# Products on the identity matrix in eight of TensorE's waits, in an attention and mixture-of-experts layer

## The chip, the cores and the metric

One core of a Trainium2 chip runs the whole layer as one program. The metric is the device time of one execution in microseconds (us), as the median of several runs.

## The reference

Four sequences of 512 tokens, width 512. Each token attends to the 64 keys that an indexer ranks highest; then a shared expert and the best 4 of 16 routed experts follow.

```python
mod = (silu(c) @ wmod).reshape(4, 6, 1, 512)            # sa, ca, ga, sb, cb, gb
h = layernorm(x) * (1 + ca) + sa
qi = hadamard((h @ wq_idx).reshape(B, S, 16, 128)); ki = hadamard(h @ wk_idx)
I = einsum('bth,bhts->bts', h @ w_iw, relu(einsum('bthd,bsd->bhts', qi, ki)))
idx = top_k(where(causal, I, -1e30), 64)
p = softmax(scores of q with the 64 chosen keys)        # 16 heads of 128
x = x + ga * ((p @ v_sel).reshape(B, S, 2048) @ wo)
h = layernorm(x) * (1 + cb) + sb
w, e = top_k(softmax(h @ gate_w.T), 4)                  # of 16 experts
x = x + gb * (shared_expert(h) * sigmoid(h @ sgate_w.T) + sum of w * expert_e(h))
```

## The kernel before

Two blocks run one after the other: attention, then the experts. Every float32 operand is split into two float16 parts and each product is three matmuls (`PASSES`), so TensorE's instruction stream is one long list of float16 matmuls with a few float32 transposes. In the attention block TensorE first transposes batch 0, computes the modulation, the keys and values (`kv`) and then the indexer of batch 0 alone; after that each stage `ph` runs the indexer of batch `bi` together with the attention of batch `bi - 1`, head by head (`body`), and ends in the output projection. The last stage has attention alone, and the last LayerNorm is transposed at its end. In the expert block TensorE runs the router, the shared expert in four blocks of tokens, and the routed experts in between. Each engine follows its own program and waits on semaphores: a head's logits wait until ScalarE and VectorE have split its projected queries (`qi_lo`), the router until VectorE has split the gate's weights (`g_lo`).

Of the kernel before, what the change touches and what calls it, by code (L numbers as in the profile page):

```python
# [15 lines left out]
F16 = mybir.dt.float16  # L16
# [6 lines left out]
P = 128  # L23
B, S, D = 4, 512, 512
KT = D // P
# [38 lines left out]
def W(eng, sem, val):  # L64

    if isinstance(val, int) and val <= 0:
        return
    eng.wait_ge(sem, val)


def attention_block(nc, io, shared):
    x, wqi_d, wki_d, wiw_d, wq_d, wk_d, wv_d, wo_d, ct_d, wmod_d = io
    x2_d, g_d, modS, ident, eps_t, wide, xs_d = shared

    with ExitStack() as ctx:
# [3 lines left out]
        def pb(name):  # L79
            return ctx.enter_context(nc.psum_tensor(name, [P, 512], F32))  # L80

        def sem(name):
            return ctx.enter_context(nc.semaphore(name))
# [7 lines left out]
        def small(i, part, kt):  # L91
            if i < 3:
                return wsm[:, part, (i * KT + kt) * HD:(i * KT + kt + 1) * HD]
            a = 3 * KT * HD + kt * H
            return wsm[:, part, a:a + H]
# [48 lines left out]
        OB = pb("OB")  # L144
        COLB = [SC[0], SC[1]]
        MODB = {2: PT, 5: OB}
        LNB = [LG[0], LG[1], PJ[0], PJ[1]]
        LNB1 = [SC[0], SC[1], PT, OB]
        VB, IB, KIB, KB = PJ[0], PJ[1], LG[0], LG[1]
        WB = [SC[0], SC[1], PT, OB]  # L150
# [5 lines left out]
        s = {n: sem("a_" + n) for n in names}  # L156
# [36 lines left out]
        def tok(t):  # L193
            return slice(t * P, (t + 1) * P)
# [29 lines left out]
        LNS = 2 * B  # L224
# [4 lines left out]
        def ln_in(m):  # L229

            return xt if m < LNS - 1 else xr
# [30 lines left out]
        def late(h):  # L262

            return not (isinstance(h, int) and h < 2)
# [598 lines left out]
        def _(pe):  # L863
            def three(out, pairs, start=True, stop=True, order=PASSES):

                n = len(pairs) * len(order)
                i = 0
                for lhsT, rhs in pairs:
                    for a, b in order:
                        ins = pe.matmul(out, lhsT(a), rhs(b), start=start and i == 0, stop=stop and i == n - 1)  # L870
                        i += 1
                return ins

            def modulation(first):

                for i in range(2) if first else range(2, 4):
                    pe.wait_ge(wm_in[ORDER[i]], 16)
                    for n in range(KT):
                        c = (i % 2 * KT + n) * B
                        for k in range(KT):  # L880
                            ins = pe.matmul(COLB[i // 2][:, c:c + B], wm_a[:, i, k, tok(n)], scT[:, k * B:(k + 1) * B],
                                            start=(k == 0), stop=(k == KT - 1))
                ins.then_inc(s["mod_mm"], 1)
                for i in () if first else range(4, 6):
                    m = ORDER[i]
                    pe.wait_ge(wm_in[m], 16)
                    for k in range(KT):
                        ins = pe.matmul(MODB[m][0:B, :], scT[:, k * B:(k + 1) * B], wm_a[:, i - 4, k, :], start=(k == 0), stop=(k == KT - 1))
                    ins.then_inc(s["mod_mm"], 1)

            def ln_transpose(m, done):

                pe.wait_ge(s["xn_ok"], TT * (m + 1))
                if m == 1:
                    pe.wait_ge(s["mod_ok"], 1)
                elif m:
                    W(pe, s["relu_ok"], 4 * H * min(m, B))
                    W(pe, s["q_lo"], H * done)
                if m > B:
                    pe.wait_ge(s["ln_aff"], KT * m)  # L900
                for k in range(KT):
                    for t in range(TT):
                        ins = pe.transpose((LNB1 if m == 1 else LNB)[k][:, tok(t)], ln_in(m)[:, t, tok(k)], ident[:])
                    ins.then_inc(s["lnT_mm"], 1)

            def kv(b):
                hh = hT[:, b % 2]
                pe.wait_ge(s["ln_lo"], KT * (b + 1))
                pe.wait_ge(s["w_lo"], 1)
                for i, bank, n in ((2, VB, HD), (3, IB, H)):  # L910
                    for t in range(TT):
                        ins = three(bank[:, t * n:(t + 1) * n],
                                    [((lambda a, t=t, k=k: hh[:, a, k, tok(t)]), (lambda c, i=i, k=k: small(i, c, k)))
                                     for k in range(KT)])
                    ins.then_inc(s["kv_mm"], 1)
                for i, bank in enumerate((KIB, KB)):
                    three(bank[:], [((lambda a, i=i, k=k: small(i, a, k)), (lambda c, k=k: hh[:, c, k, :]))
                                    for k in range(KT)]).then_inc(s["kv_mm"], 1)
# [5 lines left out]
            def logit(gi, t, q):  # L924
                n = 4 * gi + t
                if t == 0:
                    pe.wait_ge(s["qi_lo"], gi + 1)
                W(pe, s["relu_ok"], n - 1)
                three(LG[t % 2][:, 0:(t + 1) * P],
                      [((lambda a: q[:, a, tok(t)]), (lambda c: kiT[:, c, 0:(t + 1) * P]))]).then_inc(s["logit_mm"], 1)  # L930
# [18 lines left out]
                logit(h, 3, q)  # L949

            pe.wait_ge(s["ident_ok"], 1)
            ln_transpose(0, 0)
            pe.wait_ge(s["sc_ok"], 1)
            modulation(True)
            kv(0)
            pe.wait_ge(s["w_lo"], 5)
            pe.wait_ge(s["iw_ok"], 1)
# [7 lines left out]
            for ph in range(1, B + 1):  # L965
                bi, bs = ph, ph - 1
# [33 lines left out]
                def body(h, u, bi=bi, bs=bs, pv=pv, q_project=q_project, scores=scores):  # L1000
                    gi, gs = H * bi + h, H * bs + h
                    if isinstance(h, int) and h == 0:
                        if bi == 1:
                            pe.wait_ge(s["w_lo"], 9)
                        pe.wait_ge(s["iw_ok"], bi + 1)
                    project(PJ[0], wqi, h, hT[:, bi % 2]).then_inc(s["qi_mm"], 1)
                    q_project(h)
                    if isinstance(h, int) and h == 0:
                        pe.wait_ge(s["kv_lo"], 3 * bi + 3)
                    logit(gi, 0, qiT)  # L1010
                    logit(gi, 1, qiT)
                    if late(h):
                        pv(3, gs - 2, u)
                    logit(gi, 2, qiT)
                    if late(h):
                        pv(2, gs - 2, u)
                    logit(gi, 3, qiT)
                    if late(h):
                        pv(1, gs - 2, u)
                        pv(0, gs - 2, u)  # L1020
                    scores(h)
# [53 lines left out]
                if ph + 1 == B:  # L1075
                    pe.wait_ge(s["ln_aff"], KT * (ph + 3))
            ln_transpose(LNS - 1, B)


def ffn_block(nc, io, shared):  # L1080
    w13s_d, w2s_d, w13e_d, w2e_d, gate_d, out_d = io
    x2_d, g_d, modS, ident, eps_t, hT, xs_d, ys_d = shared

    with ExitStack() as ctx:
# [3 lines left out]
        def sem(name):  # L1088
            return ctx.enter_context(nc.semaphore(name))
# [55 lines left out]
        bk = [ctx.enter_context(nc.psum_tensor(f"fb{i}", [P, 512], F32)) for i in range(8)]  # L1145
# [9 lines left out]
        s = {n: sem("f_" + n) for n in names}  # L1155
# [620 lines left out]

        @block.tensor
        def _(pe):
            pe.wait_ge(s["g_lo"], 1)

            def router():
                for n in range(NT):
                    i = 0
                    for k in range(KT):
                        for a, c in PASSES:
                            ins = pe.matmul(RB[:, n * (E_ + 1):(n + 1) * (E_ + 1)], hT[:, a, k, n * P:(n + 1) * P], gw[:, c, k, :],  # L1786
                                            start=(i == 0), stop=(i == 11))
                            i += 1
                ins.then_inc(s["rt_mm"], 1)
# [25 lines left out]
            def gate_up(b, j, u):  # L1815
                v, slot, wslot_ = J * b + j, (J * b + u) % 2, (QB[b] + u) % 2
                pe.wait_ge(s["w13_lo"], QB[b] + j + 1)
                W(pe, s["h_ok"], v - 1)
                for m, (bank, done) in enumerate(((GB, "g_mm"), (UB, "u_mm"))):
                    i = 0  # L1820
                    for k in range(KT):
                        a0 = (k * 2 + m) * P
                        for a, c in PASSES:
                            ins = pe.matmul(bank[slot][:], wp13[:, wslot_, a, a0:a0 + P], hT[:, c, k, blk(b)],  # L1824
                                            start=(i == 0), stop=(i == 11))
                            i += 1
                    ins.then_inc(s[done], 1)
# [77 lines left out]
                step_down(n, d)  # L1905

            router()
            gate_up(0, 0, 0)
            back(0)
            back(1)  # L1910
# [63 lines left out]
```

## Time and profile before

| | before |
|---|---|
| median of 3 runs | 1956.03 us (1952.47 to 1957.71) |
| profiled execution: time, span | 1959.04 us, 1957.3 us |
| TensorE matmul busy | 1808.3 us (92%), 13408 matmuls |
| VectorE, ScalarE, GpSimd busy | 1350.1, 912.7, 446.1 us |
| granted TensorE clock, mean of the span | 0.964 |
| granted clock in 20 to 40 us | 0.63 |
| granted clock in 160 to 180, 180 to 200 us | 0.78, 0.79 |
| granted clock in 420 to 440, 640 to 660 us | 0.83, 0.91 |
| granted clock in 1020 to 1040 us | 0.50 |

The granted clock is a share of full speed: 1.0 is 2.4 GHz, 0.5 is 1.2 GHz, and a number between is a stretch with some of each. Times inside the span count from its start. In the rows below, the brackets give the idle time of the engine just before a group and what ended it; "warm" in this document is the higher level of the clock, "cold" the lower.

### The profile page before, as it was taken

How to read it: one execution, taken by the hardware profiler on the slowest of the kernel's cores; microseconds unless marked ns; L12 is line 12 of the kernel's file. 1: busy time of each engine (PE TensorE's matmuls, PEld its weight loads, DVE VectorE, ACT ScalarE, POOL GpSimd, SP SyncE). 2: the span in 40 equal slices, each digit the busy share in tenths (PEclk: the TensorE clock that was granted, in tenths of full speed). 3: DMA queues.
4: the chain of work that ended last, by engine and by line, in shares of the span. 5: the costliest groups of instructions: out<-in, count | busy, mean ns of one | idle time of the engine just before them, and what ended most of it. 6: DMA issues, size and time to landing. Idle time of an engine off the chain costs nothing. (4 is left out here: it accounts for less than half of the span.)

```text
span 1957.3 us, 41058 instructions
## 1 busy us (share of the span) xinstructions
PE 1808.3 (92%) x13408; PEld 1124.8 (57%) x13408; DVE 1350.1 (69%) x2904; ACT 912.7 (47%) x1879; POOL 446.1 (23%) x581
## 2 busy tenths in 40 slices
PE   6896899989999999988776999999999999999995
PEld 5452555546555566545434444688878878874442
DVE  4788777777777777887636453576667666667786
ACT  4543555245551655345423333465656656553331
POOL 0000122002210212023201750142233322415530
PEclk8998899999999999999987999999999999999998
DMA  9184433143321433235412963577778777847755
GB/s 359 45 321 150 117 63 60 28 98 67 65 56 42 84 67 67 49 89 94 81 43 67 312 219 111 203 272 256 255 248 280 255 252 253 284 150 247 253 188 182
DMA packets 258304, 309.69 MB, mean 158 GB/s; under 512 B 177288, under 2 KB 178824, under 8 KB 252048
## 3 DMA queue, kind: packets, MB, share of 16 engines
q1 hardware_dynamic: 236432, 185.47, 33.3%
q0 software_dynamic: 21760, 122.70, 17.7%
q8 instruction: 74, 1.21, 0.2%
q14 instruction: 38, 0.31, 0.0%
HBM read 199.04 MB, written 67.13 MB: 136 GB/s over the span
## 5 line engine op out<-in xcount | busy, mean ns | idle before, releaser
L1883 PE MATMUL fb<-tiles,wp 128*128 128x256 f16 (+3 forms) x3456 | 331.3, 255 | 2.3 <-DVE tiles L1668 1.8
L1883 PEld LDWEIGHTS fb<-tiles,wp 128*128 128x128 f16 (+1 forms) x3456 | 299.3, 106 | 27.5 <-DVE wp L1612 1.9
L422 POOL TENSOR_SCALAR pn<-probs,erecS 128x512 f16<-128x512 f32 x224 | 121.5, 555 | 784.5 <-DVE erecS L777 779.8
L1824 PE MATMUL fb<-wide,wp 128*128 128x512 f16 x1056 | 237.6, 382 | 4.7 <-DVE wp L1612 4.7
L1612 DVE SCALAR_TENSOR_TENSOR wp<-raw,wp 128x1024 f16<-128x1024 f32 (+1 forms) x84 | 177.9, 2118 | 45.3 <-ACT wp L1398 45.3
L537 ACT ACTIVATE probs<-probs,nmx 128x512 f32<-128x512 f32 (+3 forms) x256 | 141.2, 552 | 122.7 <-DVE nmx L785 120.4
L870 PE MATMUL PJ<-hT,wide 128*128 128x512 f16 x768 | 182.6, 382 | 0.0
L1824 PEld LDWEIGHTS fb<-wide,wp 128*128 128x128 f16 x1056 | 103.5, 98 | 131.5 <-DVE wp L1612 5.3
L870 PE MATMUL PJ<-hT,wq 128*128 128x512 f16 x768 | 176.1, 379 | 2.2 <-ACT rl L458 2.2
L1897 PE MATMUL fb<-wp,rhp 128*128 128x512 f16 (+3 forms) x864 | 165.2, 345 | 2.6 <-DVE wp L1617 2.6
L870 PE MATMUL LG<-kiT,qiT 128*128 128x128 f16 (+3 forms) x672 | 126.9, 317 | 40.6 <-DVE qiT L799 28.0
L491 ACT ACTIVATE rl<-LG 128x128 f32<-128x128 f32 (+3 forms) x256 | 102.9, 437 | 120.3 <-DVE idx L714 69.5
L1398 ACT ACTIVATE wp<-raw 128x1024 f16<-128x1024 f32 (+1 forms) x84 | 147.4, 1754 | 11.9 <-DMA raw<-in_w13s 11.9
L1840 PE MATMUL fb<-wp,hp 128*128 128x512 f16 x528 | 128.4, 396 | 20.0 <-DVE hp L1659 20.0
L714 DVE SCALAR_TENSOR_TENSOR idx<-rl,iw,idx 128x128 f32<-128x128 f32 x240 | 122.1, 545 | 31.8 <-ACT rl L491 31.8
L977 PE MATMUL OB<-pT,vv 128*128 128x128 f16 x1920 | 134.9, 222 | 6.8 <-DMA pT<-pn 5.5
L977 PEld LDWEIGHTS OB<-pT,vv 128*128 128x128 f16 x1920 | 122.8, 99 | 28.5 <-issue 7.1
L1455 ACT ACTIVATE rhp<-rhf 128x256 f16<-128x256 f32 (+1 forms) x144 | 54.8, 381 | 163.5 <-DVE rhf L1686 163.5
L1617 DVE SCALAR_TENSOR_TENSOR wp<-raw,wp 128x512 f16<-128x512 f32 (+1 forms) x84 | 100.5, 1196 | 40.4 <-ACT wp L1403 40.2
L870 PEld LDWEIGHTS PJ<-hT,wq 128*128 (+1 forms) x768 | 74.9, 98 | 90.3 <-ACT rl L458 2.7
L1897 PEld LDWEIGHTS fb<-wp,rhp 128*128 128x128 f16 (+1 forms) x864 | 83.6, 98 | 68.2 <-DVE wp L1617 2.8
L870 PEld LDWEIGHTS PJ<-hT,wide 128*128 (+1 forms) x768 | 74.8, 98 | 75.9 <-issue 2.8
(243 smaller groups left out, 2790.1 us busy)
## 6 DMA issues: line engine op xcount, KB each, us to landing
raw<-in_w13s SPq DMA_DIRECT2D x44, 512.0 KB, 4.4
sorted_scratch<-xr SPq DMA_DIRECT2D x20, 1024.0 KB, 13.1
tiles<-sorted_scratch SPq DMA_DIRECT2D x32, 512.0 KB, 4.1
expert_scratch<-yb SPq DMA_DIRECT2D x32, 512.0 KB, 3.2
raw<-in_w2s SPq DMA_DIRECT2D x44, 256.0 KB, 2.9
wo<-in_wmod SPq DMA_DIRECT2D x6, 1024.0 KB, 13.0
xt<-in_x SPq DMA_DIRECT2D x20, 256.0 KB, 3.6
oT<-in_wqi SPq DMA_DIRECT2D x4, 1024.0 KB, 9.0
```

Source lines behind the costliest of these rows:

```text
L422: pool.tensor_scalar(pn_of(u, b == B - 1)[:, HI, span(t)], probs[:, span(t)], erecS[:, i:i + 1], 1.0, ALU.mult, ALU.mult).then_inc(s["pn_h ...
L491: act.activation(rl[:, t % 2, 0:(t + 1) * P], LG[t % 2][:, 0:(t + 1) * P], ACT.Relu, scale=1.0 / (SQ * SQ)).then_inc(s["relu_ok"], 1)
L537: act.activation(probs[:, span(t)], probs[:, span(t)], ACT.Exp, scale=-1.0, bias=nmx[:, t:t + 1], accum_out=esum[:, i:i + 1]).then_inc(s[" ...
L714: ins = dve.scalar_tensor_tensor(out=idx[:, span(t)], in0=r, scalar=iw[:, t, bass.ds(h, 1)], in1=idx[:, span(t)], op0=ALU.mult, op1=ALU.add)
L870: ins = pe.matmul(out, lhsT(a), rhs(b), start=start and i == 0, stop=stop and i == n - 1)
L977: ins = pe.matmul(OB[:, tok(t)], vv[:, bs % 2, a, k, :], pT[:, u, c, block_of(t, k), :], start=(k == 0 and n == 0), stop=(k == t and n == 2))
L1398: act.activation(wp13[:, slot, HI, 0:width], raw13[:, slot, 0:width], ACT.Copy, scale=SW).then_inc(s["w13_hi"], 1)
L1612: dve.scalar_tensor_tensor(out=wp13[:, slot, LO, 0:width], in0=raw13[:, slot, 0:width], scalar=SW, in1=wp13[:, slot, HI, 0:width], op0=ALU ...
L1824: ins = pe.matmul(bank[slot][:], wp13[:, wslot_, a, a0:a0 + P], hT[:, c, k, blk(b)], start=(i == 0), stop=(i == 11))
L1840: ins = pe.matmul(YB[t][:], hp[:, slot, a, tok(t)], wp2[:, wslot_, c, 0:D], start=at(j, 0) and i == 0, stop=at(j, J - 1) and i == 2)
L1883: ins = pe.matmul(HB[ct][0:m, g, 0:w], wp13[:, slot, a, a0:a0 + m], xT[:, u, c * KT + kt, 0:w], start=(kt == 0 and p == 0), stop=(kt == KT ...
L1897: ins = pe.matmul(RYB[t][:, 0:n_], rhp[0:m, u, a, ct, rows_], wp2[0:m, slot, c, ct * D + d0:ct * D + d0 + n_], start=(ct == 0 and p == 0), ...
```

## The change

A helper issues `n` float16 matmuls of 128 x 256 elements, with the identity matrix's bytes as both operands, into a PSUM bank that is free there. It is called at seven places of TensorE's program; the place in `body` runs once in each of three stages, so 341 products are added in all. The 32 at the end of the attention block and the 24 at the start of the expert block lie in one wait.

```diff
+def keep_busy(pe, bank, ident, n):
+    halves = ident[:].bitcast(F16)
+    for _ in range(n):
+        pe.matmul(bank[:, 0:2 * P], halves[:, 0:P], halves[:, 0:2 * P], start=True, stop=True)
...
             def ln_transpose(m, done):
+                if m == LNS - 1:
+                    pe.wait_ge(s["ln_aff"], KT * m)
+                    keep_busy(pe, LNB[0], ident, 40)
                 pe.wait_ge(s["xn_ok"], TT * (m + 1))
...
             pe.wait_ge(s["ident_ok"], 1)
+            keep_busy(pe, LNB[0], ident, 50)
             ln_transpose(0, 0)
             pe.wait_ge(s["sc_ok"], 1)
             modulation(True)
+            keep_busy(pe, OB, ident, 55)
             kv(0)
...
                     if isinstance(h, int) and h == 0:
                         pe.wait_ge(s["kv_lo"], 3 * bi + 3)
+                    if isinstance(h, int) and h == 1:
+                        keep_busy(pe, OB, ident, 60 if bi == 1 else 32)
                     logit(gi, 0, qiT)
...
             ln_transpose(LNS - 1, B)
+            keep_busy(pe, WB[0], ident, 32)
...
         def _(pe):
+            keep_busy(pe, bk[7], ident, 24)
             pe.wait_ge(s["g_lo"], 1)
...
             router()
+            keep_busy(pe, bk[7], ident, 16)
             gate_up(0, 0, 0)
```

## Rows read from the trace of the kernel before

**Rows 1.** Timeline from the start: start, us, engine, line, operation, out<-in, count

```profile
25.26 0.17 DVE L607 TENSOR_SCALAR modS<-SC 128x16 f32<-128x16 f32 x1
...
31.74 5.41 PE L870 MATMUL PJ<-wsm,hT 128*128 128x128 f16 x96 [7.15 <-DVE hT L649]
```

**Rows 2.** Timeline of TensorE, heads 1 and 2 of the first two-stage batch

```profile
182.21 3.38 PE L870 MATMUL LG<-kiT,qiT 128*128 128x128 f16 x12 [8.39 <-DVE qiT L799]
185.38 2.76 PE L870 MATMUL SC<-kT,qT 128*128 128x512 f16 x9
...
198.89 1.47 PE L870 MATMUL SC<-kT,qT 128*128 128x512 f16 x9
```

**Rows 3.** Timeline of TensorE around the border of the two blocks

```profile
1020.03 1.97 PE L903 MATMUL LG<-ident,xr 128*128 128x128 f32 x8 [5.04 <-DVE xr L643]
...
1039.65 7.96 PE L1824 MATMUL fb<-wide,wp 128*128 128x512 f16 x24 [2.58 <-DVE wp L1612]
...
1053.20 5.34 PE L1824 MATMUL fb<-wide,wp 128*128 128x512 f16 x24
```

## The prediction

> TensorE is busy 92% of the span, and around the change its waits are short; what they cost beyond themselves is the granted clock, which reads 0.63, 0.83, 0.91 and 0.50 in the stretches that hold the filled waits. So the change can give back only the slow matmuls behind a wait, where TensorE then sets the pace.
>
> The start: modS is written by VectorE at 25.26 with no idle before it, behind its weight splits, so faster transposes and modulation ahead of it gain nothing; the keys' products begin at 31.74 either way [rows 1]. If the filling has raised the clock, their 5.41 us become about the 4.04 that the same 96 take in the second such stage: 1.4 us, of which I count half, since two later waits on ScalarE (2.1 and 3.1 us) may swallow it.
>
> Head 1 of the first two-stage batch waits 8.39 us; behind it 12 logit matmuls take 3.38 us and nine scores 2.76, where the warm nine take 1.47 [rows 2]. Sixty products at about 0.11 us, an estimate from the warm pace, last 6.4 us and fit. That saves about 3 us, less what the next waits on VectorE take: 2 us. The two later batches have shorter waits and colds: 1.5 us each, kept, as TensorE is full afterwards.
>
> The last LayerNorm: its two groups of transposes take 1.97 and 1.91 us behind 5.04 us of idle; at the full clock half, and ScalarE and VectorE wait for them: 1.9 us. The shared expert's first products take 7.96 us against 5.34 later, but later waits on VectorE follow, so I count 0.5 of the 2.6 [rows 3].
>
> Sum: 0.7 + 2 + 3 + 1.9 + 0.5 = 8 us, from 1956.0 to 1948.
>
> The strongest way to the other side: the filling itself runs at the low clock, its 55 and 60 products take about 12 and 13 us, outlast their waits by 4 to 5 us each, and push everything behind them back, ending at 1966 us.
>
> I predict 1948 us, between 1940 and 1956; faster by over 0.3% 0.57, within 0.3% 0.34, slower 0.09.

## The result, and the profile after

| | before | after |
|---|---|---|
| median of 20 runs | 1957.55 us (1952.07 to 1964.99) | 1953.66 us (1947.34 to 1960.83) |
| ratio after / before, 95% interval | | 0.9975 (0.9964 to 0.9986) |
| span of the profiled execution | 1957.3 us | 1951.7 us |
| granted TensorE clock, mean of the span | 0.964 | 0.976 |

The change is faster by 0.25%: by the ratio 4.9 us of 1957.55, by its interval 2.7 to 7.0; the two medians lie 3.9 us apart. Two lines from the head of the page of after and its row of the granted clock, in 40 slices:

```profile
span 1951.7 us, 41739 instructions
...
PE 1839.8 (94%) x13749; PEld 1153.7 (59%) x13749; DVE 1349.6 (69%) x2904; ACT 911.4 (47%) x1879; POOL 446.5 (23%) x581
...
PEclk8999999999999999999997999999999999999998
```

Busy time says nothing about the gain: TensorE is busy 31.5 us longer (1839.8 against 1808.3) and the kernel is shorter, since the added time is the filling. The clock does say something. These are the stretches of the table of before, with the granted clock as the third number from the end of a row:

```profile
20.00:40.00 20.00, 18.58 (x179) 15.25 (x180) 12.99 (x12) 12.98 (x13) 0.00 (x0) 0.76 1.04 400
160.00:180.00 20.00, 17.01 (x108) 10.69 (x108) 15.56 (x43) 10.65 (x24) 2.09 (x4) 0.91 0.11 42
180.00:200.00 20.00, 15.41 (x102) 9.02 (x103) 14.94 (x33) 9.38 (x22) 2.08 (x4) 0.91 0.58 112
420.00:440.00 20.00, 19.63 (x147) 11.57 (x148) 15.43 (x44) 11.01 (x33) 4.17 (x8) 1.00 0.38 58
640.00:660.00 20.00, 19.53 (x138) 10.97 (x138) 15.41 (x44) 11.32 (x35) 4.17 (x8) 1.00 0.33 50
1020.00:1040.00 20.00, 17.19 (x256) 12.25 (x256) 10.48 (x63) 4.99 (x9) 1.50 (x10) 0.83 0.34 109
```

It rose in all six: 0.63 to 0.76, 0.78 to 0.91, 0.79 to 0.91, 0.83 and 0.91 to 1.00, 0.50 to 0.83. (The stretches are fixed in time, and the filling counts in them; by the border the kernel after is 5.4 us ahead.) What answers to [rows 1] in the timeline of after, with the second filling and two later logits:

```profile
23.64 8.99 PE L75 MATMUL OB<-ident 128*128 128x256 f16 x55
...
27.57 0.17 DVE L614 TENSOR_SCALAR modS<-SC 128x16 f32<-128x16 f32 x1
...
34.05 4.05 PE L877 MATMUL PJ<-wsm,hT 128*128 128x128 f16 x96 [1.42 <-DVE hT L656]
...
59.79 2.07 PE L877 MATMUL LG<-kiT,qiT 128*128 128x384 f16 x6 [2.08 <-ACT rl L498]
...
74.97 1.31 PE L877 MATMUL LG<-kiT,qiT 128*128 128x384 f16 x6 [3.13 <-ACT rl L498]
```

modS came 2.3 us later than in [rows 1] (27.57 against 25.26): the first weights landed later, and all that hangs on them moved. The 96 products are warm, 4.05 us against 5.41. The two later logits in the kernel before, behind waits of the same length:

```profile
58.83 1.31 PE L870 MATMUL LG<-kiT,qiT 128*128 128x384 f16 x6 [2.08 <-ACT rl L491]
...
73.25 2.42 PE L870 MATMUL LG<-kiT,qiT 128*128 128x384 f16 x6 [3.13 <-ACT rl L491]
```

To [rows 2] answer:

```profile
172.05 6.71 PE L75 MATMUL OB<-ident 128*128 128x256 f16 x60
180.74 2.02 PE L877 MATMUL LG<-kiT,qiT 128*128 128x128 f16 x12 [1.98 <-DVE qiT L806]
183.19 1.48 PE L877 MATMUL SC<-kT,qT 128*128 128x512 f16 x9 [0.43 <-DVE qT L779]
...
193.55 1.14 PE L877 MATMUL LG<-kiT,qiT 128*128 128x128 f16 x6 [3.38 <-DVE qiT L806]
...
198.38 1.47 PE L877 MATMUL SC<-kT,qT 128*128 128x512 f16 x9
```

Logits and scores behind the filled wait are warm (2.02 for 3.38, 1.48 for 2.76). But the wait of the next head on VectorE is now 3.38 us, where before it was 1.82, and that head starts cold: its first six logits take 1.14 us, before 0.67. That head in the kernel before:

```profile
195.58 0.67 PE L870 MATMUL LG<-kiT,qiT 128*128 128x128 f16 x6 [1.82 <-DVE qiT L799]
```

To [rows 3] answer:

```profile
1014.64 1.09 PE L913 MATMUL LG<-ident,xr 128*128 128x128 f32 x8 [0.68 <-DVE xr L650]
...
1030.54 3.58 PE L75 MATMUL fb<-ident 128*128 128x256 f16 x16
1033.90 6.58 PE L1840 MATMUL fb<-wide,wp 128*128 128x512 f16 x24
...
1046.07 5.34 PE L1840 MATMUL fb<-wide,wp 128*128 128x512 f16 x24
```

The last transposes are warm (1.09 for 1.97). The 16 products behind the router are cold themselves (3.58 us for 16) and only part of the shared expert's first products is warm (6.58 between 7.96 and 5.34).

### The profile page after: what moved, and what is told of

Read it like the earlier page. It is cut to its first block and busy times, and to the rows that moved or that the text cites. A ratio compares the mean times of both kernels' runs of the same rounds, so it can differ in the third digit from the quotient of the medians.

```text
span 1951.7 us, 41739 instructions
## 1 busy us (share of the span) xinstructions
PE 1839.8 (94%) x13749; PEld 1153.7 (59%) x13749; DVE 1349.6 (69%) x2904; ACT 911.4 (47%) x1879; POOL 446.5 (23%) x581
## 5 line engine op out<-in xcount | busy, mean ns | idle before, releaser
L877 PE MATMUL LG<-kiT,qiT 128*128 128x128 f16 (+3 forms) x672 | 121.4, 306 | 27.2 <-DVE qiT L806 16.2
L989 PE MATMUL OB<-pT,vv 128*128 128x128 f16 x1920 | 133.3, 221 | 5.3 <-DMA pT<-pn 5.3
```

Source lines behind the costliest of these rows:

```text
L989: ins = pe.matmul(OB[:, tok(t)], vv[:, bs % 2, a, k, :], pT[:, u, c, block_of(t, k), :], start=(k == 0 and n == 0), stop=(k == t and n == 2))
```

## The experiments

Each run was timed against the kernel before in five rounds.

| run | ratio to before | 95% interval |
|---|---|---|
| middle: only the fillings ahead of head 1, three batches | 0.9966 | 0.9951 to 0.998 |
| border: only those at the border of the blocks | 1.0 | 0.9987 to 1.0014 |
| start: only the two at the start | 0.9981 | 0.9962 to 0.9999 |
| narrow: all 341 products, 4 columns each | 1.0 | 0.9985 to 1.0015 |
| no_border: start and heads, without the border | 0.9997 | 0.9983 to 1.001 |
| sixty: only the 60 of the first two-stage batch | 1.0062 | 1.004 to 1.0083 |
| wide_start: all 341, only the start's have 256 columns | 0.9998 | 0.9979 to 1.0017 |
| wide_heads: all 341, only the heads' have 256 | 1.0002 | 0.9987 to 1.0017 |
| wide_border: all 341, only the border's have 256 | 1.0004 | 0.9987 to 1.0021 |

### The same instructions without the work: narrow

```diff
-        pe.matmul(bank[:, 0:2 * P], halves[:, 0:P], halves[:, 0:2 * P], start=True, stop=True)
+        pe.matmul(bank[:, 0:4], halves[:, 0:P], halves[:, 0:4], start=True, stop=True)
```

> All the places and counts of the change, but each product has 4 columns instead of 256: the same added instructions, weight loads and bank, hardly any work in the array. Theory (the clock): the waits are occupied but the granted clock still falls, the logits and scores behind head 1's wait take about 3.4 and 2.7 us as before, the last transposes about 1.9 us, and the time is within 1.5 us of before. Rival (the added instructions themselves, by fetching or ordering, and not the clock): 4 to 5 us faster, as with the whole change.

It took as long as before, with the same 41739 instructions as the change. Timeline of TensorE in narrow, head 1 of the first two-stage batch:

```profile
174.02 1.64 PE L75 MATMUL OB<-ident 128*128 128x4 f16 x60
182.99 3.38 PE L877 MATMUL LG<-kiT,qiT 128*128 128x128 f16 x12 [7.32 <-DVE qiT L806]
186.16 2.32 PE L877 MATMUL SC<-kT,qT 128*128 128x512 f16 x9
```

Sixty products and their weight loads took 1.64 us, 7.32 us of idle followed, and the logits were cold: 3.38 us, as in [rows 2]. The mean clock of the span was 0.962. So the gain of the change is the clock's, and not that of the added instructions or their place in the code.

### The parts alone, the rest taken out: middle, border, start

Each removes the calls of the other two groups, as here for start:

```diff
-                    keep_busy(pe, LNB[0], ident, 40)
...
-                        keep_busy(pe, OB, ident, 60 if bi == 1 else 32)
...
-            keep_busy(pe, WB[0], ident, 32)
...
-            keep_busy(pe, bk[7], ident, 24)
...
-            keep_busy(pe, bk[7], ident, 16)
```

> Only the filling ahead of head 1's logits is kept, in the three two-stage batches (60, 32 and 32 products). Theory (the clock, mostly here): the 12 logits and nine scores behind each filled wait take about 2.0 and 1.48 us, as with the whole change, instead of 3.38 and 2.76, and this alone is 3 to 6 us faster than before, over half of what the whole change gives. Rival (VectorE sets the pace around these heads and takes the gain back; the whole change gains elsewhere): the same short logits and scores, but the next waits grow by as much, and the time is within 1.5 us of before.

> Only the filling at the border of the two blocks is kept (40, 32, 24 and 16 products). Theory: the transposes of the last LayerNorm take 1.09 and 1.04 us instead of 1.97 and 1.91, ScalarE and VectorE follow them, and the time falls by about 2 us; the 16 products behind the router end as late as the weights' split, so that the shared expert's first products give almost nothing. Rival (the border carries the gain of the whole change): 4 to 5 us faster. Second rival (VectorE's router work swallows it): within 1 us of before.

> Only the two fillings at the start are kept (50 and 55 products). Theory: kv's 96 products take 4.05 us instead of 5.41, but weight loads and splits on DMA, ScalarE and VectorE set when they begin, so the time is within 1.5 us of before. If the late weights seen with the whole change (kv began at 34.05 us instead of 31.74) come from the filling, kv begins near 34 us here too, and the time is the same or 1 us longer; if they are the scatter of that one run, kv begins between 31 and 33 us.

Border showed no gain, nearest to its second rival; its theory's 2 us still lie inside the interval (2.5 us faster to 2.7 slower), the 4 to 5 us of its first rival don't. Middle and start were faster, 6.7 us (3.9 to 9.6) and 3.7 us (0.2 to 7.4). In start's trace kv began at 32.25 us, and in middle's, without this filling, at 34.37, so the late weights seen with the whole change are scatter, and not the filling's doing. The theory had put start within 1.5 us, as only kv's own products could gain; the time leaves that open, but the distances below show more.

### Two parts together, and one filling alone: no_border, sixty

> The four fillings at the border of the blocks are taken out, those at the start and ahead of the three heads' logits are kept. By the distances in the traces so far the start gives about 3.5 us (from kv's first product to the last logit of batch 0 87.6 us instead of 91.0 to 91.6) and the three heads about 3 us, so the theory that these two carry the whole gain expects 5 to 8 us less than before, at least as much as the whole change. Rival (the border belongs to the gain, or the parts take from one another): 2 to 4 us less than before.

> Only the 60 products in the first two-stage batch are kept. Theory (VectorE takes this one back): logits and scores behind the wait are warm, but head 2's logits begin about 12.8 us after head 1's instead of 13.2 to 13.4, because the next wait on VectorE grows from about 1.9 to 3.4 us; the time is within 1.5 us of before. Rival (this batch, with the longest wait, carries what the three fillings gave together): 4 to 7 us less than before, and fewer of the following waits of about 3 us end in cold matmuls.

Neither came out as the theory said: no_border was as fast as before, and sixty, with one part of a change that makes the kernel faster, was slower by 0.62%, or 12 us. Its trace shows where: from the routed experts' first step to the end TensorE took 707.9 us, in the ten other traces 696.1 to 697.8. TensorE in the routed experts' loop of sixty:

```profile
1447.89 1.37 PE L1894 MATMUL fb<-tiles,wp 128*128 128x256 f16 x11
1453.41 2.93 PE L1894 MATMUL fb<-tiles,wp 128*128 128x256 f16 x13 [4.14 <-issue]
...
1581.48 1.37 PE L1894 MATMUL fb<-tiles,wp 128*128 128x256 f16 x11
1586.72 1.99 PE L1894 MATMUL fb<-tiles,wp 128*128 128x256 f16 x13 [3.87 <-issue]
```

A run of 24 matmuls stops after the eleventh, twice, 133.3 us apart, for 4.14 and 3.87 us, with "issue" as the cause: no engine and no transfer of data was waited for. In the kernel before the loop shows such a pause too, and it is short:

```profile
1448.67 2.79 PE L1883 MATMUL fb<-tiles,wp 128*128 128x256 f16 x24 [0.19 <-issue]
```

In the windows of both long pauses the instruction queue moved one transfer of 0.02 MB; so it did in the 9 and 7 us just ahead of them, which have no pause, so this settles nothing. The edit left this loop's instructions as they are; the number of products ahead of it differs, so the place of the loop in the code is the likely cause, argued and not shown. The Trainium skill, page "Runtime: NRT & Kernel Launch", section "Instruction fetch mechanics", says that a taken branch to a target outside the pages that are loaded stalls for a fetch; the pauses of 3.87 and 4.14 us would fit that, but they begin in the middle of a run of matmuls, and no run here shows that a jump is where they begin.

What hangs on this: a kernel with products taken out can't be trusted to compare to a microsecond with one that has them. Hence the last three runs.

### The parts at one place of the code: wide_start, wide_heads, wide_border

All 341 products stay, with 4 columns, and one group's calls get the change's 256:

```diff
-def keep_busy(pe, bank, ident, n):
+def keep_busy(pe, bank, ident, n, w=4):
...
-        pe.matmul(bank[:, 0:2 * P], halves[:, 0:P], halves[:, 0:2 * P], start=True, stop=True)
+        pe.matmul(bank[:, 0:w], halves[:, 0:P], halves[:, 0:w], start=True, stop=True)
...
-            keep_busy(pe, OB, ident, 55)
+            keep_busy(pe, OB, ident, 55, 2 * P)
```

> All 341 products are kept, with 4 columns each, and only the two fillings at the start (50 and 55) have the change's 256 columns. Theory (the start carries about half, when its filling reaches kv): where kv begins warm, the distance from kv's first product to the last logit of batch 0 is 87.6 us instead of 91.0 to 91.6, and the time is 2 to 4 us less than before. Rival (chance of the first loads eats it): within 1 us of before.

> All 341 products are kept, with 4 columns each, and only those ahead of head 1's logits in the three two-stage batches (60, 32, 32) have 256. Theory: the second and third batch keep 1.4 and 0.8 us, the first keeps about half a us because the next wait on VectorE grows, so the time is 2 to 3.5 us less than before. Rival (the heads carry all, as the run with these fillings alone seemed to say): 5 to 7 us less. Second rival (all taken back): within 1 us.

> All 341 products are kept, with 4 columns each, and only those at the border of the blocks (40, 32, 24, 16) have 256. Theory: the warm transposes advance the expert block by 0.6 us, since ScalarE needs only the first two banks at once, and the warm first products of the shared expert by some tenths more; the time is within 1.5 us of before. Rival (the border carries what the other two don't): 3 to 5 us less.

No part alone stands clear of before in the time; the intervals reach 2.5 us (heads, border) and 4.1 us (start) to the faster side. So 5 to 7 us from the heads alone and 3 to 5 us from the border alone are excluded, while the 2 us at the lower end of the theories for start and heads are not. Middle had 0.9966 with the same three fillings as wide_heads, and the two intervals do not touch; why isn't shown. What each part does is read from distances, the differences of start times in one trace, which need no second run. "Filled" means with 256 columns; the traces of all eleven kernels are used, before and after among them.

| distance | not filled | filled |
|---|---|---|
| kv's first product to the last logit of batch 0 | 91.0 to 91.6 (7 traces, mean 91.3) | 87.6, 87.6, 88.6, 91.4 |
| first two-stage batch: head 0's logits to the first head that waits for nothing | 83.7 to 88.2 (6, mean 86.1) | 84.7 to 88.2 (5, mean 86.8) |
| second batch: head 0's logits to head 2's | 23.5 to 24.4 (7, mean 24.0) | 22.55 to 22.56 (4) |
| third batch: the same | 23.3 to 23.5 (7, mean 23.4) | 22.54 to 22.56 (4) |
| last transposes to the request for the gate's weights | 7.66 to 7.70 (8) | 7.05, 7.05, 7.06 |
| last transposes to the routed experts' first step | 225.1 to 229.1 (8, mean 227.3) | 227.3, 227.6, 229.0 |

By the first row the start gains 2.8 to 3.7 us in three traces (after, start, wide_start) and nothing in the fourth. In these three kv's 96 products were warm, 4.04 to 4.05 us; in the other eight they took 5.41 to 6.53 us. Sorted by that, the distances show more: the first two-stage batch took 83.7, 84.0 and 84.7 us behind a warm kv and 86.5 to 88.2 in the other eight, whether its own wait was filled or not, and the lead lasts to the end of the attention block:

| kv's first product to the last transposes | heads not filled, or only the 60 | all three heads filled |
|---|---|---|
| kv not warm | 988.3 to 990.6 (5, mean 989.4) | 986.7 to 987.7 (3, mean 987.4) |
| kv warm | 982.1, 983.1 | 980.6 |

A warm kv goes with 6.8 us less in either column, the filled heads with 2.0 us less in either row. By what path a warm kv shortens the first two-stage batch isn't shown.

These are TensorE's rows of the fourth trace, no_border:

```profile
21.45 7.94 PE L75 MATMUL OB<-ident 128*128 128x256 f16 x55
32.03 5.61 PE L877 MATMUL PJ<-wsm,hT 128*128 128x128 f16 x96 [2.64 <-DVE hT L656]
```

and of wide_start, where it worked:

```profile
23.66 8.64 PE L75 MATMUL OB<-ident 128*128 128x256 f16 x55
32.29 4.04 PE L877 MATMUL PJ<-wsm,hT 128*128 128x128 f16 x96
```

kv begins at the same time in both. In no_border the modulation ended earlier, so the 55 products did too, and after 2.64 us of idle the first products are cold again (5.61 for 4.04). The heads, in wide_heads:

```profile
183.23 2.02 PE L877 MATMUL LG<-kiT,qiT 128*128 128x128 f16 x12 [2.05 <-DVE qiT L806]
...
196.05 1.14 PE L877 MATMUL LG<-kiT,qiT 128*128 128x128 f16 x6 [3.39 <-DVE qiT L806]
...
421.91 2.02 PE L877 MATMUL LG<-kiT,qiT 128*128 128x128 f16 x12 [0.88 <-DVE qiT L806]
...
431.27 0.67 PE L877 MATMUL LG<-kiT,qiT 128*128 128x128 f16 x6
```

In the first batch head 2's logits come 12.82 us after head 1's, against 13.20 in narrow: 0.4 us. The wait ahead of them is 3.39 us and they are cold, as in all five traces with this wait filled. In the second batch TensorE is the one that is waited for: head 2's logits follow with no wait, and 1.4 us are kept.

At the border, the request for the gate's weights in wide_border (transposes at 1022.26) and in wide_heads (1020.47), on the DMA queue of SyncE:

```profile
1029.32 0.34 SPq L1252 DMA_DIRECT2D graw<-in_gate  x1
```

```profile
1028.17 0.34 SPq L1252 DMA_DIRECT2D graw<-in_gate  x1
```

7.06 against 7.70 us: the warm transposes advance the expert block by 0.6 us, and at the first step of the routed experts no lead shows, in a scatter of 4 us. In between it was larger. The same two runs, wide_border first, behind a wait in the shared expert and behind a later one on VectorE:

```profile
1066.09 3.60 PE L1814 MATMUL fb<-id,wide 128*128 128x128 f16 x32 [5.86 <-DVE racc L1535]
...
1166.59 5.28 PE L1856 MATMUL fb<-wp,hp 128*128 128x512 f16 x12 [3.67 <-DVE hp L1674]
```

```profile
1066.92 3.60 PE L1814 MATMUL fb<-id,wide 128*128 128x128 f16 x32 [5.86 <-DVE racc L1535]
...
1166.90 2.75 PE L1856 MATMUL fb<-wp,hp 128*128 128x512 f16 x12 [3.74 <-DVE hp L1674]
```

Counted from the transposes, the filled border is 2.6 us ahead at the first of these places (43.83 against 46.45) and 2.1 us at the second (144.33 against 146.43). There the filled kernel's 12 matmuls are cold (5.28 us) and the other's warm (2.75 us), behind waits of nearly one length, and the lead is lost.

## Why the prediction was right in its direction and too high in its sum

**The main cause.** The matmuls behind the filled waits ran at the higher level of the clock. Shown by the run that keeps all 341 added products with 4 columns in place of 256: the same instructions, a granted clock of 0.962 in place of 0.976, and a ratio to before of 1.0 (0.9985 to 1.0015) where the change has 0.9975 (0.9964 to 0.9986). The Trainium skill, page "TensorE: Matmul & The Clock Gate", section "What's actually happening", says that a gate sets this clock by how busy the engine has been; the trace agrees, logits of 3.38 us behind an empty wait and of 2.02 us behind a filled one. By distances in the traces, each of one execution, most of what the kernel keeps comes from the start: 6.8 us where the filling reaches the first keys and values, against 2.0 us from the three heads and none that shows from the border of the blocks.

**The sum.** Forecast was 1948 us, 8 us less than before; measured were 1953.66 us, inside the range of 1940 to 1956, and by the ratio 4.9 us less (2.7 to 7.0). The mechanism held; the terms were mis-sized, in both directions, so that the total came out near is partly luck. The chances leaned the other way: faster by over 0.3% had 0.57, while the measured 0.25% lies within 0.3%, which had 0.34; its interval, 0.14 to 0.36%, leaves either open.

**The start: forecast 0.7 us, far too low.** The prediction counted 1.4 us for the first 96 products of the keys and values and halved it, since two later waits on ScalarE might swallow it. They swallowed nothing: both are 2.08 and 3.13 us long in the traces of before and after. The 96 products took 4.05 us where the filling reached them and 5.41 to 6.53 in the seven traces without it. More came behind them: in the three traces where they were warm, the last logit of batch 0 came 87.6 to 88.6 us after the first of them, against 91.0 to 91.6 without the filling, and the first two-stage batch took 83.7 to 84.7 us against 86.5 to 88.2. At the end of the attention block the lead was 6.8 us, both among kernels with the heads filled (980.6 against a mean of 987.4) and among those without (982.1 and 983.1 against 989.4). Behind the waits in between, whose lengths hardly change, the matmuls are cold or warm from trace to trace; why a warm start leaves fewer of them cold isn't shown. In one trace of four the filling ended 2.64 us early and gave nothing.

**The first two-stage batch: forecast 2 us, gone.** The prediction let "the next waits on VectorE" take a third of the 3 us. They took it all. The logits of the next head followed those of the filled one 0.4 us sooner, its wait grew from about 1.9 to 3.4 us, and so it started cold in all five traces with this wait filled. Up to the first head that waits for nothing the distance was 87.4 us with the wait filled and 87.2 without, in the mean of four traces each with a cold start. VectorE sets the pace there, and a filled wait moves the cold spell one head on.

**The second and third batch: forecast 1.5 us each, measured 1.4 and 0.8 us.** With the wait filled, the distance from head 0's logits to head 2's was 22.54 to 22.56 us in all four traces of both batches; without, it was 24.0 and 23.4 in the mean. TensorE has no waits behind them, so what it gains stays. The third has less to gain, as its cold spell ended sooner (2.95 and 2.26 us for logits and scores before, where the second had 3.38 and 2.72).

**The border: forecast 1.9 us for the transposes and 0.5 for the shared expert, gone.** That ScalarE and VectorE wait for both groups of transposes was the wrong step. ScalarE starts on the first group, and the second is done before it is asked for; the expert block began 0.6 us earlier, not 1.9. The 16 products behind the router were cold (3.58 us) and warmed the shared expert's first products only in part. Still, of two runs that keep all 341 products, the one in which only the border's have 256 columns was 2.6 us ahead of the one in which only the heads' have them, 44 us behind the transposes; the shared expert's first products had taken 6.04 us there against 8.17. At 144 us the lead was 2.1 us, and there its 12 matmuls were cold behind a wait on VectorE of 3.67 us (5.28 us) where the other's were warm behind 3.74 (2.75 us). By the first step of the routed experts, 227.3 to 229.0 us after the transposes, the kernels with this wait filled had no lead over the others (225.1 to 229.1, mean 227.3). So about the prediction's 2.4 us arose, more of it in the shared expert and less in the transposes, and were not kept to there, within a scatter of 4 us. With the other products taken out, this part alone gave 1.0 (0.9987 to 1.0014).

**The other side.** The filling did run cold at first (the 55 products took 8.99 us, where the warm pace would give 6), but it outlasted neither of the two waits named: 1.42 and 1.98 us were left.

Put together, the distances give 6.8 us for the start in three traces of four and 2.0 for the heads, some 7 us in the mean, an estimate from single executions, next to 4.9 measured (2.7 to 7.0). The times of the parts neither confirm nor refute this division. Each part widened alone, with all products kept, gave 0.9998 (start), 1.0002 (heads) and 1.0004 (border), within 0.15 to 0.19% either way; with the other products taken out, the start gave 0.9981 and the heads 0.9966. Start and heads together came out at 0.9997; its one trace is that in which the start's filling ended too early, and how often that happens isn't known. What the products taken out do to the code behind them, which may have cost one run 12 us, stays open here.

## What to carry to other kernels

Filling a wait pays only where TensorE sets the pace behind it: look at the next wait on each later row, and if another engine ends it, the time saved comes back as a longer wait, and that wait may be the next cold one. A filling of fixed length suits a wait of fixed length; at the start, where the first products began anywhere between 31.74 and 34.37 us, it ended too early in one trace of four. To test a part of such a change, keep every instruction and take the work out of it, since products taken out move the code behind them. Then follow the lead along the whole trace: the start's 1.4 us grew, and the border's 2.6 us vanished.

## What the runs showed of the hardware that wasn't expected

- One run lost more than the change gained, with no change to the instructions that lost it: with 60 products alone the kernel was 12 us slower, and the routed experts' loop paused for 4.14 and 3.87 us where the kernel before paused for 0.19 us. The place of the loop in the code is the likely cause, not a shown one.
- The router's 192 products pause once, for 0.5 to 1.4 us with no cause shown, at a product that depends on the number added ahead of it: after 154 with 105 added, 163 with 96, 158 with 229, 190 with 325. These sums are 259, 259, 387 and 515, steps of 128 products. With none, 60 and 124 added no such pause shows, though the same steps would put the last two at 71 and 135.
- Waits of one length end in both levels of the clock. The 3.13 us ahead of batch 0's logits ended in matmuls of 2.42 us (cold) in before and of 1.31 us in after; one of 2.08 us in 1.31 us before and in 2.07 us after. What decides it isn't shown.
